# Slot-by-slot scratch for attention operands, with query and key rows ordered depth, head

### What does this kernel compute?

```
qkv = (_gn(x) @ qkv_w + qkv_b)              # layer 0; q, k, v per head, T = 1024, HD = 16
attn = (q * SCALE) @ k.T + rel_h + rel_w    # rel_h = q . Rh, rel_w = q . Rw, by rows and columns of the key
x = x + softmax(attn) @ v @ proj_w + proj_b
t = t + causal_softmax(q1 @ k1.T * scale) @ v1 @ w_proj          # layer 1, on layernorm(t)
t = t + sum_top2 gate_e * (gelu(ln(t) @ w1_e + b1_e) @ w2_e + b2_e)
```

### What does the change do?

The columns of the query and key weights are reordered once at the start (by ScalarE for layer 0, by VectorE for layer 1) from head, depth to depth, head. Scratch holds an operand's slots one after the other (a level used by two slots is written twice, by one transfer with a broadcast source), so a whole operand comes back in one transfer where four to six were issued. The relative terms are laid out so that the two parts of each are adjacent. In `attention1` each `load_pair(p)` moves ahead of `gather(p)`.

```diff
-PAIR_LOADS = 16 * (2 * (4 + 3) + 3)
+PAIR_LOADS = 16 * (2 * 3 + 1)
-        scr = nc.dram_tensor("scr", [C, 2, 3, T], BF16).ap()
-        scr32 = nc.dram_tensor("scr32", [C, 4, T], F32).ap()
-        scr1 = nc.dram_tensor("scr1", [C, 2, 3, T], BF16).ap()
-        scr_rel = nc.dram_tensor("scr_rel", [P, NH, T], F32).ap()
+        scr_q = nc.dram_tensor("scr_q", [6, C, T], BF16).ap()
+        scr_k = nc.dram_tensor("scr_k", [4, C, T], BF16).ap()
+        scr1_q = nc.dram_tensor("scr1_q", [6, C, T], BF16).ap()
+        scr1_k = nc.dram_tensor("scr1_k", [6, C, T], BF16).ap()
+        scr32_q = nc.dram_tensor("scr32_q", [3, C, T], F32).ap()
+        scr32_k = nc.dram_tensor("scr32_k", [3, C, T], F32).ap()
+        scr_w = nc.dram_tensor("scr_w", [2 * HS, NH, T], F32).ap()
+        scr_h = nc.dram_tensor("scr_h", [2 * HS, NH, T], F32).ap()
+        def slots(scratch):
+            return scratch.rearrange("n (d h) t -> (n d) h t", h=NH)
...
+            def spill(dst, src, done):
+                if dst.shape[0] > 1:
+                    src = src.unsqueeze(1).to_broadcast([C, dst.shape[0], T])
+                    sp.dma_start(dst.rearrange("n c t -> c n t"), src).then_inc(done, 16)
+                else:
+                    sp.dma_start(dst[0], src).then_inc(done, 16)
+            def spill_queries(dst):
+                spill(dst[0:2], split[:, 0, 0], spill_q)
+                spill(dst[4:5], split[:, 0, 0], spill_q)
+                spill(dst[2:4], split[:, 0, 1], spill_q)
+                spill(dst[5:6], split[:, 0, 2], spill_q)
+            def spill_keys(dst):
+                spill(dst[0:3:2], split[:, 1, 0], spill_k)
+                spill(dst[1:4:2], split[:, 1, 1], spill_k)
...
             def levels_back(it, st):
-                fill_slots(qr, scr_d, 0, Q_SLOTS, slice(0, NH), qr_in)
+                sp.dma_start(qr[0:C, :, :], slots(scr_q)).then_inc(qr_in, 16)
...
             def spill_wide(it, st):
-                sp.dma_start(scr32[:, 0], rest_of[0]).then_inc(spill_q, 16)
-                sp.dma_start(scr32[:, 1], raw_of[0]).then_inc(spill_q, 16)
+                spill(scr32_q[0:2], rest_of[0], spill_q)
+                spill(scr32_q[2:3], raw_of[0], spill_q)
...
-                sp.dma_start(scr32[:, 2], rest_of[1]).then_inc(spill_k, 16)
-                sp.dma_start(scr32[:, 3], raw_of[1]).then_inc(spill_k, 16)
+                spill(scr32_k[0:3:2], rest_of[1], spill_k)
+                spill(scr32_k[1:2], raw_of[1], spill_k)
...
             def load_copy(p, c):
-                sp.dma_start(qs_raw[W_HI:W_HI + WS, slot, c], scr_rel[R_W_HI:R_W_HI + WS, heads]).then_inc(done, 16)
-                sp.dma_start(qs_raw[W_LO:W_LO + WS, slot, c], scr_rel[R_W_LO:R_W_LO + WS, heads]).then_inc(done, 16)
-                for dst, src in quarter_rows(p, c, c):
-                    sp.dma_start(dst, src).then_inc(done, 16)
-                for n, (q, _) in enumerate(S_PARTS):
-                    a = QK_ROWS + n * HD
-                    sp.dma_start(qs_raw[a:a + HD, slot, c], scr32_d[:, q, heads]).then_inc(done, 16)
+                sp.dma_start(qs_raw[0:2 * HS, slot, c], scr_w[:, heads]).then_inc(done, 16)
+                quarter(p, c, c, done)
+                sp.dma_start(qs_raw[QK_ROWS:P, slot, c], slots(scr32_q)[:, heads]).then_inc(done, 16)
...
             def slots1(it):
-                sp.dma_start(scr1[:, 0], split[:, 0]).then_inc(spill_q, 16)
+                spill_queries(scr1_q)
                 sp.wait_ge(lvl3_k1, upto("lvl3_k1", it, "mix", 1))
-                sp.dma_start(scr1[:, 1], split[:, 1]).then_inc(spill_k, 16)
-                sp.wait_ge(spill_q, upto("spill_q", it, "mix", 16))
+                spill_keys(scr1_k)
+                spill(scr1_k[5:6], split[:, 1, 0], spill_k)
+                spill(scr1_k[4:5], split[:, 1, 2], spill_k)
+                sp.wait_ge(spill_q, upto("spill_q", it, "mix", 64))
                 sp.wait_ge(rel_full, upto("rel_full", it, "mix", incs("rel_full", "mix", kind_of(it))))
-                fill_slots(qr, scr1_d, 0, Q_SLOTS, slice(0, 2), l1_first)
-                sp.wait_ge(spill_k, upto("spill_k", it, "mix", 16))
-                fill_slots(kr, scr1_d, 1, K_SLOTS, slice(0, 2), l1_first)
-                fill_slots(qr, scr1_d, 0, Q_SLOTS, slice(2, NH), l1_in)
-                fill_slots(kr, scr1_d, 1, K_SLOTS, slice(2, NH), l1_in)
+                sp.dma_start(qr[0:C, 0:2, :], slots(scr1_q)[:, 0:2]).then_inc(l1_first, 16)
+                sp.wait_ge(spill_k, upto("spill_k", it, "mix", 64))
+                sp.dma_start(kr[0:C, 0:2, :], slots(scr1_k)[:, 0:2]).then_inc(l1_first, 16)
+                sp.dma_start(qr[0:C, 2:NH, :], slots(scr1_q)[:, 2:NH]).then_inc(l1_in, 16)
+                sp.dma_start(kr[0:C, 2:NH, :], slots(scr1_k)[:, 2:NH]).then_inc(l1_in, 16)
...
                 for p in range(PAIRS):
-                    gather(it, 1, p)
                     if p + 1 < PAIRS and next_lead(it):
                         sp.wait_ge(negmax_in, upto("negmax_in", it, "attn1", 16 * (p + 1)))
                         load_pair(p)
+                    gather(it, 1, p)
```

More of the change, by code:

```diff
@@ L28 @@
 QUARTERS, QROWS = 4, HS // 4
-W_HI, MAX_ROW, W_LO, H_HI, H_LO, QK_ROWS = 0, HS - 1, HS, 2 * HS, 2 * HS + QROWS, 2 * HS + 2 * QROWS
-S_PARTS = ((0, 2), (0, 3), (1, 2))
-R_H_LO, R_W_LO, R_H_HI, R_W_HI = 0, HS, 2 * HS, 3 * HS
-PAIR_LOADS = 16 * (2 * (4 + 3) + 3)
+W_LO, MAX_ROW, W_HI, H_PARTS, QK_ROWS = 0, HS - 1, HS, 2 * HS, 2 * HS + 2 * QROWS
+R_H_LO, R_W_LO, R_W_HI, R_H_HI = 0, HS, 2 * HS, 3 * HS
+PAIR_LOADS = 16 * (2 * 3 + 1)
 GN_EPS, LN_EPS, GATE_EPS = 1e-5, 1e-5, 1e-9
@@ L148 @@
     "lvl3_k1": {"next_mix": 1}, "wide3": _QKV0, "lev_chain": {"p_qkv0": 7, "qkv0": 7},
-    "spill_q": {"p_qkv0": 48, "qkv0": 48, "next_mix": 16}, "spill_k": {"p_qkv0": 48, "qkv0": 48, "next_mix": 16},
-    "qr_in": {"p_qkv0": 96, "qkv0": 96}, "ab_in": {"p_qkv0": 128, "qkv0": 128},
+    "spill_q": {"p_qkv0": 96, "qkv0": 96, "next_mix": 64}, "spill_k": {"p_qkv0": 64, "qkv0": 64, "next_mix": 64},
+    "qr_in": {"p_qkv0": 16, "qkv0": 16}, "ab_in": {"p_qkv0": 32, "qkv0": 32},
     "pair_a_in": {"attn0": 2 * PAIR_LOADS}, "pair_b_in": {"attn0": PAIR_LOADS},
-    "turn_a_in": {"attn0": 32 * PAIRS}, "turn_b_in": {"attn0": 32 * PAIRS},
-    "rel_lead_bf": {"p_rel": NH, "rel": NH}, "spill_rel": {"p_rel": 32, "rel": 32},
-    "l1_in": {"next_mix": 192}, "l1_first": {"next_mix": 192},
+    "turn_a_in": {"attn0": 16 * PAIRS}, "turn_b_in": {"attn0": 16 * PAIRS},
+    "rel_lead_bf": {"p_rel": NH, "rel": NH}, "spill_rel": {"p_rel": 48, "rel": 48},
+    "l1_in": {"next_mix": 32}, "l1_first": {"next_mix": 32},
     "rel_full": {"p_rel": 2 * REL_FILLS, "rel": 2 * REL_FILLS},
@@ L320, in build @@
         first_x = ctx.enter_context(nc.semaphore("first_x"))
+        heads_set = ctx.enter_context(nc.semaphore("heads_set"))
         cst = sb("cst", [P, C_END])
@@ L394, in build @@
         psO, psM = psOM[:, 0, :], psOM[:, 1, :]
-        scr = nc.dram_tensor("scr", [C, 2, 3, T], BF16).ap()
-        scr32 = nc.dram_tensor("scr32", [C, 4, T], F32).ap()
-        scr_d = scr.rearrange("(h d) s l t -> d s l h t", d=HD)
-        scr1 = nc.dram_tensor("scr1", [C, 2, 3, T], BF16).ap()
-        scr1_d = scr1.rearrange("(h d) s l t -> d s l h t", d=HD)
-        scr32_d = scr32.rearrange("(h d) s t -> d s h t", d=HD)
-        scr_rel = nc.dram_tensor("scr_rel", [P, NH, T], F32).ap()
+        scr_q = nc.dram_tensor("scr_q", [6, C, T], BF16).ap()
[6 more added lines that the diff above has]
+        scr_h = nc.dram_tensor("scr_h", [2 * HS, NH, T], F32).ap()
+        scr_h_parts = scr_h.rearrange("(r a) h t -> a r h t", a=2)
+        raw_w = [probs[0:C + 1 - l, 0, 256 + 2 * C * l:256 + 2 * C * (l + 1)] for l in (0, 1)]
+        def slots(scratch):
+            return scratch.rearrange("n (d h) t -> (n d) h t", h=NH)
         loads = [
-            (au[0:2 * HS, :], hots), (probs[:, 0, 0:2 * P], masks), (wqkv[1][:, :], w_qkv1),
+            (au[0:HS, :], hots[HS:2 * HS, :]), (au[HS:2 * HS, :], hots[0:HS, :]), (probs[:, 0, 0:2 * P], masks), (wqkv[1][:, 2 * C:], w_qkv1[:, 2 * C:]), (raw_w[1], w_qkv1[:, 0:2 * C]),
             (wp[0][0:C, :], w_p0), (wp[0][C:C + 1, :], b_p0), (wp[1][:, :], w_p1), (gw[0:C, :], gate_w),
@@ L414, in build, with head_rows @@
         loads += [(il[a + i:a + j, :], w_hots[i:j]) for a in (W_HI, W_LO) for i, j in ((0, 16), (16, WS - 1))]
[L415 to L423, removed]
+        loads += [(il[H_PARTS + a:QK_ROWS:2, n * QROWS * WS:(n + 1) * QROWS * WS], hots[0:QROWS, 0:QROWS * WS])
+                  for a in range(2) for n in range(QUARTERS)]
+        first_loads = [(cst[:, :], consts), (raw_w[0][0:C, :], w_qkv0[:, 0:2 * C]), (raw_w[0][C:C + 1, :], b_qkv0[:, 0:2 * C]),
+                       (wqkv[0][0:C, 2 * C:], w_qkv0[:, 2 * C:]), (wqkv[0][C:C + 1, 2 * C:], b_qkv0[:, 2 * C:])]
+        n_setup, n_ones = 31, 8
+        def head_rows(l):
```

(79 more changed lines are left out.)

### Where does the old version spend its time?

How to read it: one execution, slowest core, us unless ns; L and a number is a source line. 1 busy time by engine, 2 the same in 40 slices (tenths; PEclk the granted TensorE clock), 3 DMA queues, 4 the chain that set the end, 5 groups by cost and what they waited for, 6 DMA issues and landing times.

```text
span 2109.0 us, 24922 instructions
## 1 busy us (share of the span) xinstructions
PE 1729.6 (82%) x8867; PEld 693.9 (33%) x8928; DVE 1221.8 (58%) x2496; ACT 1071.8 (51%) x1375; POOL 298.9 (14%) x191
## 2 busy tenths in 40 slices
PE   1578487998879986998879988899879988899858
PEld 0122232343323432343323433234323433234333
DVE  6753675546754675736755467546767366654631
ACT  0246344674446733665446744557336754566433
POOL 6112100401023100501014010221005010200000
PEclk7589588999999998999989999999989999899979
DMA  6845544355345446364344554453464553331200
GB/s 137 151 74 111 94 121 74 80 95 142 70 75 118 73 107 116 68 112 122 73 72 83 91 142 75 73 117 76 105 115 80 100 128 61 71 69 50 36 11 8
DMA packets 73359, 188.56 MB, mean 89 GB/s; under 512 B 22804, under 2 KB 24469, under 8 KB 66580
## 3 DMA queue, kind: packets, MB, share of 16 engines
q1 hardware_dynamic: 71316, 186.47, 44.6%
q10 hardware_dynamic: 1920, 0.49, 0.1%
HBM read 115.62 MB, written 58.20 MB: 82 GB/s over the span
## 4 chain that ended last, share of the span: by engine, by line
PE 56%; DVE 21%; DMA 9%; ACT 6%; issue 4%; SPq 3%; another core or an unknown queue 2%; ACTq 0%; DVEq 0%
PE psS L692 12%; DVE mx L1429 9%; PE psOM L744 7%; PE psT L722 6%; PE psT L865 5%; PE psOM L752 5%; PE psS L879 4%; PE psT L725 4%; DMA qs<-negr 4%; DVE mrow L1531 3%; DVE qs L1558 2%; PE psT L642 2%; DMA qr<-negb 2%; DVE x L1540 1%
## 5 line engine op out<-in xcount | busy, mean ns | idle before, releaser
L1118 ACT ACTIVATE probs<-psT 128x1024 f32<-128x1024 f32 (+7 forms) x768 | 622.5, 836 | 578.0 <-PE psT L722 299.9
L1429 DVE TENSOR_REDUCE mx<-psS 128x1 f32<-128x512 f32 (+3 forms) x1152 | 684.0, 641 | 371.6 <-remote 167.9
L722 PE MATMUL psT<-qs,ks 128*128 128x512 f32 x768 | 351.8, 533 | 90.8 <-DMA qs<-negr 65.7
L692 PE MATMUL psS<-ka,qa 128*128 128x512 bf16 x707 | 292.7, 421 | 36.3 <-DVE mx L1429 16.7
L744 PE MATMUL psOM<-probs,v 128*32 128x512 f32 x1536 | 226.6, 613 | 3.7 <-issue 2.4
L725 PE MATMUL psT<-qr,kr 97*128 97x512 bf16 (+3 forms) x576 | 194.3, 366 | 23.0 <-DMA qr<-negb 20.7
L722 PEld LDWEIGHTS psT<-qs,ks 128*128 128x128 f32 x768 | 147.1, 205 | 170.3 <-DMA qs<-negr 67.9
L692 PEld LDWEIGHTS psS<-ka,qa 128*128 128x128 bf16 x768 | 74.3, 100 | 347.9 <-DVE mx L1429 281.9
L865 PE MATMUL psT<-xf,w1s 97*128 97x512 f32 x384 | 182.2, 607 | 1.8 <-DVE mrow L1531 1.8
L879 PE MATMUL psS<-probs,w2s 128*96 128x512 f32 x384 | 180.7, 596 | 0.8 <-ACT att L1177 0.8
L1558 DVE TENSOR_TENSOR qs<-psOM,qs 32x768 fp32r<-32x768 f32 x128 | 121.8, 952 | 94.2 <-ACT qs L1152 92.3
(11 more groups left out here) (163 smaller groups left out, 1719.5 us busy)
## 6 DMA issues: line engine op xcount, KB each, us to landing
scr_rel<-qs SPq DMA_DIRECT2D x16, 1536.0 KB, 12.7
qs<-scr_rel SPq DMA_DIRECT2D x96, 256.0 KB
qs<-scr SPq DMA_DIRECT2D x144, 128.0 KB
scr<-split SPq DMA_DIRECT2D x24, 576.0 KB, 4.6
qs<-scr_rel SPq DMA_DIRECT2D x192, 64.0 KB
qr<-scr SPq DMA_DIRECT2D x48, 192.0 KB, 7.7
scr<-kr SPq DMA_DIRECT2D x24, 384.0 KB, 11.5
ks<-scr SPq DMA_DIRECT2D x72, 128.0 KB
```

Source lines behind the costliest of these rows:

```text
L692: last = mm(bank[:, 0:n], q[0:rows, h, t * P:(t + 1) * P], k[0:rows, h, kc * HALF:kc * HALF + n], start=True, stop=not diagonal)
L722: last = mm(o[:, a:b], ks[:, p % 2, hh, keys], qs[:, p % 2, kt // 2 % 2, hh, a:b], start=True, stop=True)
L1118: A(probs[:, n % 4, q0:T], psT[:, t_slot(ts, m), q0:T], ACT.Exp).then_inc(t_free, 1)
L1429: V.reduce_max(mx[layer][:, p % 2, (h % 2) * NT + t, kc:kc + 1], psS[:, s_bank(st, fill), 0:max_cols(layer, t, kc)], AX).then_inc(s_free, 1)
```

### What were the times without the change?

| what | value |
|---|---|
| median of 3 runs | 2110.44 us |
| profiled execution: own time, span | 2110.76 us, 2109.0 us |
| TensorE (PE), VectorE, ScalarE, GpSimd busy | 82%, 58%, 51%, 14% of the span |
| data moved | 188.56 MB in 73359 packets, mean 89 GB/s; main queue busy 44.6% of 16 engines' span |
| chain that ended last, by engine | PE 56%, DVE 21%, DMA 9%, ACT 6%, issue 4%, SPq 3% |
| issue to landing, median: `qs<-negr` 16 KB; `kr<-scr` 64 KB; `scr<-split` 576 KB | 2.2 us; 2.3 us; 4.6 us |

### What happened to the run time?

Run time went down by 4.1%.

The kernel after takes 2026.97 us (median of 4 runs, 2024.95 to 2028.4) against 2113.03 us before in the same comparison (4 runs): a ratio of 0.9589, 95% interval 0.9564 to 0.9614. It is 86 us faster, where 15 us were forecast.

What follows compares the result with a forecast made beforehand. TensorE was taken to pace the kernel, waiting for transfers at two places per image: the start of layer-0 attention and the mix. 2110 - 54 (row wait) + 32 (mix) + 7 (layer-0 spills) = 2095 us, range 2058 to 2138.

Steps and rivals of the forecast that it cites:

- the wait for the row of layer-1 pair 2: Layer-1 attention: the sum had no term for it, naming waits only at the start of layer-0 attention and the mix.
- the larger spills of the mix: Mix, layer-1 queries and keys: twice the bytes end near 988, stalling TensorE 3 to 5 us per image, 25 to 40 lost.
- The load of pair 1 will be over long before the row of layer-0 pair 0 is sent: Start of layer-0 attention: load_pair(1) starts near 792.7, leaving 1.5 us of each 8.2 us wait, about 54 us gained.
- The larger layer-0 spills: Layer-0 spills grow some 1.7 MB per image, ending close to where pair 2's gathers start; priced at 5 to 10 us.
- Fewer issues on the queue gain little: DMA queue: issuing fewer transfers was said to gain little, as the queue mostly waits; no size was given.

### Why the prediction missed

It forecast 2095 us (2058 to 2138), 15 us below before; the kernel took 2027. The direction was right. Two terms of about 26 us each failed: it put the wait for the row of layer-1 pair 2 at nothing (it was worth 26 us), and it priced the larger spills of the mix at 32 us of loss (the stretch grew by 7 us). The main cause of the 86 us is the order of the loads: in the kernel before, two small rows of negated maxima per image were sent while a 2.4 MB operand load held the DMA engines, and TensorE stood until they landed; after the change the loads are issued a gather earlier and end sooner, before the rows are sent. The stretches behind those two rows (from the sending of one to the sending of the next) hold 78 of the 79 us that the two traces differ by over seven images. The order alone, put into the kernel before, took 2036.2 us (75 of the 86 us); the single transfers alone, with the old order, 2072.1 us (39 of the 86); in that comparison the kernel before took 2110.9 us. They overlap: either of them makes the row of layer-1 pair 2 land in time (the single transfers in six of seven images), and only the order does so for the row of layer-0 pair 0.

- *The load of pair 1 will be over long before the row of layer-0 pair 0 is sent: 54 us gained.* Right in mechanism: the wait fell by 65.7 - 17.6 = 48 us, the stretch behind the row by 51.9 us. The place was wrong. The forecast let the load start where the load of pair 0 had, 831.02 - 792.71 = 38.3 us ahead of the row; it starts 800.8 - 781.8 = 19.0 us ahead, as the program makes it wait for the row of layer-1 pair 2 (16.7 us of the queue's time in that image), and it ends near 799.2 us, 1.6 us before the row is sent. The forecast also counted the first image, which kept 13.0 of its 14.2 us. So the size came out in part by luck. That it is a collision was seen when the load was moved later instead: the wait for the row went as well (16.1 us), but another small transfer, a part of the relative terms, then stood behind the load on the same queue (63.0 us for 17.2), and the kernel took 2109.8 us.
- *The sum had one collision per image where there are two.* The missing term is the row of layer-1 pair 2, which ran into the load of pair 0 in the same way. TensorE's waits for the layer-1 rows are small in the list of waits (20.7 us in total over 16), and the sum left them out, but the stretch behind this row lost 26.4 us, of which the fall of those waits, to 3.7 us, makes 17.0 at most. Part of the rest is the clock. Before, in an image in which TensorE waited 2.25 us for this row, from 1301.2 to 1303.5 us, its next matmuls ran at a granted clock of 0.50, the lower level, 1.2 GHz:

```profile
1303.00:1309.00 6.00, 5.31 (x16) 2.12 (x18) 2.96 (x5) 3.25 (x4) 0.00 (x0) 0.50 0.00 0
```

  After, the same stretch of that image, behind a wait of at most 0.3 us, ran at 1.00, 2.4 GHz:

```profile
1254.00:1260.00 6.00, 5.67 (x32) 1.87 (x30) 5.38 (x9) 4.74 (x6) 0.00 (x0) 1.00 1.00 187
```

  What the lower level costs is seen in one shape of product in the kernel before, inside that stretch and at its end (start us, us):

```profile
1305.79 0.63 PE L725 MATMUL psT<-qr,kr 97*128 97x512 bf16 x1
...
1309.32 0.38 PE L725 MATMUL psT<-qr,kr 97*128 97x512 bf16 x1
```

  In another image before, the same row was sent at 808.8 us and cost 1.7 us of waiting. There the clock stayed at 1.00 behind the wait, and the stretch lost only 22.2 - 20.7 = 1.5 us, no more than the wait:

```profile
812.00:818.00 6.00, 5.56 (x30) 2.04 (x32) 4.41 (x8) 4.27 (x5) 0.00 (x0) 1.00 0.07 16
```

  With the load of pair 0 alone moved ahead of its gather, the kernel before took 2089.7 us (2110.9 without), and this stretch fell by 26.5 us.
- *Twice the spill bytes end near 988 us, so the first maxima of the mix stall 3 to 5 us per image: 25 to 40 us lost.* Of the terms that the sum had, this one was mis-sized the most, 32 us for 7. It took the 7.8 us from the first spill to the key refill, in the kernel before, as time of transfer. The second of the two spills was issued at 973.42 and took 4.6 us to land:

```profile
973.42 0.32 SPq L530 DMA_DIRECT2D scr<-split  x1
```

  So both were over near 978.0, 5.7 us behind the start at 972.34. The other 2 us are the queue's: it waited until 977.46 for the last product of the relative terms, while the spills were under way, then issued six query refills (2.65 us), and the key refill came behind those.

```profile
SPq L532 <- PE psOM L667: 3.7, 1, 3.7
```

  After the change the key refill waits for the landing of the last spill and is issued at 943.41, so twice the bytes took 943.41 - 933.34 = 10.1 us, not 15.6:

```profile
SPq L559 <- DMA scr_k<-split: 1.9, 1, 1.9
```

  The one refill transfer of the keys took 4.4 us to land there, where 2.5 were forecast, which is 947.8 us, and the first maxima start at 948.6, as the view of their line in the kernel after shows:

```profile
L934 PE MATMUL psT<-kr,qr x23: 217/327/391, 948.6 to 966.0; 96*128 96x512 bf16 x11, 96*128 96x128 bf16 x4, 96*128 96x256 bf16 x4, 96*128 96x384 bf16 x4
```

  That is 15.3 us behind the spill, as before (987.6 - 972.3). The slack was just enough. The stretch from the gate scores to the first maxima grew by 6.7 us over seven images, 2.6 of them in the last; most of the rest lies in two images, and its cause stays open: with the order alone, and the old spills, that stretch grew by 3.6 us too. With the layer-1 spill doubled and nothing else (on top of the new order) the key refill went out 11.2 us behind the first spill, TensorE waited some 1 us for it per image, and the kernel took 2044.9 us, a ratio of 0.9653 for 0.963. So the time of the spill did grow about with its bytes, from a smaller base than forecast, and the loss is a few us, not 32.
- *The larger layer-0 spills cost 5 to 10 us at the gathers of pair 2.* No cost is seen: the stretch from the row of layer-0 pair 2 to the gate scores shrank by 5.4 us, and TensorE's wait for the relative terms fell from 17.2 to 12.9 us.
- *Fewer issues on the queue gain little.* Half wrong: the queue does mostly wait, but a load in seven transfers ends sooner, after 17.4 us for at most 19.9. With the old order kept, that saved the row of layer-1 pair 2, some 2 us late before, in six of seven images. Whether the shorter issue (3.7 for 7.4 us) or the fewer packets of the load do it stays open.

Against the forecast of -15 the terms are: row of layer-0 pair 0 -52 for -54, row of layer-1 pair 2 -26 for 0, mix +7 for +32, layer 0 -5 for +7. The other stretches, the traces' starts and ends and the spread of the runs make up the rest.

The Trainium skill says in "DMA: Bandwidth & Descriptors", section "Issuing engines are not separate DMA queues", that transfers started by different engines run on the same 16 DMA engines and interleave. That they share the engines agrees with the trace of the kernel before: the row goes out on ScalarE's queue and the load on SP's, and the row took 9.9 us for the usual 2.2. The interleaving was little help to it here: it landed about when the load had drained.

### What carries over to other kernels?

Look at what small transfer the critical engine is about to need while a bulk load is in flight; put the load where none is, and check what stands behind its new place. When a gap between two issues is to be scaled by bytes, first take out of it what the queue was waiting for and issuing. Count a short wait of TensorE with the slower stretch behind it, not by its own length.

### What was not expected of the hardware?

The layer-1 spill of the kernel after, twice the bytes in rows of 2 KB for 6 KB, was not slower per byte. The busy times of the stretch of the mix from first spill to key refill, after, and from first spill to query refill, before (last column GB/s, the one before it DMA's share), show it:

```profile
933.00:944.00 11.00, 9.73 (x46) 4.33 (x45) 7.12 (x7) 8.36 (x10) 2.52 (x4) 1.00 0.84 249
```

```profile
972.00:978.00 6.00, 6.00 (x31) 2.61 (x30) 3.30 (x3) 4.77 (x6) 0.31 (x1) 1.00 0.65 198
```

By an estimate, 249 GB/s at 84% busy is 296 GB/s of busy time, and 198 at 65% is 305: nearly the same. The operand loads run at much less, 173 GB/s at 94% in 821 to 831 us before and, with single transfers, 164 at 89% after:

```profile
781.00:795.00 14.00, 12.93 (x75) 4.32 (x75) 10.64 (x18) 8.01 (x11) 0.00 (x0) 1.00 0.89 164
```

What limits them was not tried.
